# One accumulator bank for value and sum products, a fourth maximum bank and sixteen probability tiles in a fused attention and convolution kernel

**Profile.** One profiled execution on the slowest core, in us unless ns is written; L12 is line 12 of the kernel. 1 busy time (PEld: TensorE's weight loads), 2 busy tenths in 40 slices (PEclk: granted clock), 3 DMA queues, 4 the chain that ended last, 5 costly groups with the idle time before them and its releaser, 6 DMA issues. The chain is left out here.

```text
span 4291.3 us, 82398 instructions
## 1 busy us (share of the span) xinstructions
PE 4042.1 (94%) x20277; PEld 1972.5 (46%) x20277; DVE 3617.7 (84%) x5250; ACT 2450.8 (57%) x4584; POOL 3536.1 (82%) x1552
## 2 busy tenths in 40 slices
PE   7979999999999999999999999999999999877766
PEld 4534444444444444444444444444444444333322
DVE  3379999999899999998999999999999999377988
ACT  1216666666566666665666666666666666524344
POOL 3439999999889999998899999999999999846566
PEclk9959999999999999999999999999999999988888
DMA  6931100110011001100110011001100000030201
GB/s 194 284 85 39 40 20 21 41 40 20 20 41 40 20 21 41 40 20 21 41 40 20 21 41 40 20 21 41 40 20 21 21 20 17 7 94 15 74 20 39
DMA packets 213798, 184.92 MB, mean 43 GB/s; under 512 B 115986, under 2 KB 140740, under 8 KB 213316
## 3 DMA queue, kind: packets, MB, share of 16 engines
q1 hardware_dynamic: 213508, 181.74, 15.8%
HBM read 122.10 MB, written 59.24 MB: 42 GB/s over the span
## 5 line engine op out<-in xcount | busy, mean ns | idle before, releaser
L759 ACT ACTIVATE prob<-st 128x512 f32<-128x512 f32 x4096 | 2154.3, 602 | 1307.3 <-PE st L624 1049.1
L817 DVE TENSOR_REDUCE block_max<-mx 128x1 f32<-128x512 f32 x4096 | 2562.8, 683 | 340.7 <-PE mx L631 327.3
L488 POOL TENSOR_TENSOR prob_sum<-prob_sum,prob 128x1024 f32<-128x1024 f32 x768 | 1928.8, 2511 | 126.9 <-POOL prob_sum L488 95.3
L631 PE MATMUL mx<-keys,max_queries 96*128 96x512 f32 x4096 | 1647.9, 426 | 38.0 <-DMA keys<-k_scratch 27.6
L624 PE MATMUL st<-queries,keys 97*128 97x512 f32 x4096 | 1576.2, 411 | 1.4 <-ACT prob L759 1.3
L488 POOL TENSOR_TENSOR prob_sum<-prob 128x1024 f32<-128x1024 f32 x448 | 1066.8, 2381 | 251.9 <-ACT prob L759 251.9
L631 PEld LDWEIGHTS mx<-keys,max_queries 96*128 96x128 f32 x4096 | 778.4, 191 | 733.3 <-DVE block_max L817 562.5
L643 PE MATMUL acc<-prob,values 128*32 128x512 f32 x8192 | 1038.7, 602 | 0.0
L624 PEld LDWEIGHTS st<-queries,keys 97*128 97x128 f32 x4096 | 777.8, 190 | 520.7 <-ACT prob L759 283.6
L1200 POOL TENSOR_TENSOR conv<-conv,weighted_pixels 128x512 f32<-128x512 f32 x192 | 315.4, 1674 | 204.9 <-DVE conv L1258 121.3
L643 PEld LDWEIGHTS acc<-prob,values 128*32 128x32 f32 x8192 | 194.6, 109 | 426.9 <-issue 226.4
(11 more groups left out here) (122 smaller groups left out, 1426.9 us busy)
## 6 DMA issues: line engine op xcount, KB each, us to landing
max_queries<-q_scratch SPq DMA_DIRECT2D x384, 64.0 KB, 1.9
queries<-q_scratch SPq DMA_DIRECT2D x384, 64.0 KB, 1.9
keys<-k_scratch SPq DMA_DIRECT2D x168, 128.0 KB, 2.5
x<-in_x SPq DMA_DIRECT2D x18, 512.0 KB, 4.2
q_scratch<-high SPq DMA_DIRECT2D x32, 256.0 KB, 4.2
k_scratch<-high SPq DMA_DIRECT2D x16, 512.0 KB, 4.9
q_scratch<-low SPq DMA_DIRECT2D x32, 256.0 KB, 5.0
k_scratch<-low SPq DMA_DIRECT2D x16, 512.0 KB, 5.0
```

The source lines that it names most:

```text
L488: ops.tensor_tensor(psum[k][:, :, :], a[:, :, :], prob[(first + i) % RING][:, :, :], ALU.add).then_inc(added[own], 1)
L631: nc.tensor.matmul(mx[bank(j, p)][:, :], qm[p][:, h, ns * P:(ns + 1) * P], kk[gp][0:SPLIT, h, blk * CH:(blk + 1) * CH], start=True, stop=T ...
L759: nc.scalar.activation(prob[s % RING][:, h, :], st[bank(i, p)][:, :], ACT.Exp).then_inc(exp_done, 1)
L817: nc.vector.tensor_reduce(bmax[p][:, j // MB, j % MB:j % MB + 1], mx[bank(j, p)][:, :], AX.X, ALU.max).then_inc(mx_taken, 1)
```

**Starting point.**

| | before |
|---|---|
| time, median of 3 runs (us) | 4298.28 (4297.22 to 4299.57) |
| profiled execution, its own time (us) | 4293.3 |
| its span (us) | 4291.3 |
| TensorE busy | 4042.1 us, 94% |
| VectorE busy | 3617.7 us, 84% |
| GpSimd busy | 3536.1 us, 82% |
| ScalarE busy | 2450.8 us, 57% |

**Task.**

```python
# x: (2, 256, 64, 64); layer 0
m = resize(mask, (B, 1, H, W), method='bilinear')
q = proj(Wq, bq) / sqrt(hd);  k = proj(Wk, bk);  v = proj(Wv, bv)      # (16, 4096, 32) each
attn = softmax(einsum('bnd,bmd->bnm', q, k), axis=-1)
fuse = einsum('bnm,bmd->bnd', attn, v)
hybrid = conv1x1(concat([x, fuse], axis=1), Wf, bf)
x = hybrid * m + x * (1.0 - m)
# layer 1
edge = relu(bn(dwconv3x3(x, edge_w), ...))
att = sigmoid(relu(mean(x, axis=(2, 3)) @ fc1_w.T) @ fc2_w.T)
out = einsum('bchw,oc->bohw', concat([x * att, edge], axis=1), fusion_w) + fusion_b
out = dwconv3x3(bn(out, ...), deform_w)
out = bn(einsum('bchw,oc->bohw', out, balance_w) + balance_b, ...)
return out * x
```

**Patch.** In attention, value and sum products share one PSUM bank: after a unit's value products ScalarE copies both halves out, the sum products then use the same bank, and ScalarE copies them out whole. The halves of the numerator are added by VectorE from the two copies; those of the denominator are added behind their way through memory, in the column layout. The bank that comes free is a fourth for maximum blocks. The ring has 16 tiles in place of 8, and `ORDER` and the constants of the schedule are new. For the memory of the ring, four weights of the image stage are stored to DRAM in the projection stage and loaded again at the start of the image stage, and the first image's mask is upsampled at the start of the image stage, not at the end of the projections.

```diff
-RING = 8
-ORDER = ("msmsmsVmsmsmsmsVsmsmsmsmsmVmsmsmsmsmsVVVsmsmsmssmsmsmsVVsmmsmssSVsmssmmsVV"
-         "mssmsmmssmsmSmssmsmmVmssmsmmVmsmssmmVmmsmssmSmsmsmsmVmssmsmmVSsmsmsmsSsmsms")
-SCORES_AHEAD = 13
-BLOCKS_AHEAD = 29
-TAKE_NUM, TAKE_DEN, INVERT = 24, 32, 40
-ADD_AFTER = [43, 51, 54]
-NUM_AFTER, DEN_AFTER = 6, 13
-SCALE_AFTER = 4
+MAX_BANKS = 4
+RING = 16
+ORDER = ("ssmsmmsmmssmVsmsmsmsmsmsmsmsmsVVmsmsmsmsmsmsmsmsVVVsmssmmsmsVVmsssVVVVsmms"
+         "msmmssmsVmsmssmmsmsmsmsmVmssmmsmsmsmsmVVmsmmsmsmsmsmsSSSmsmssmmsmsmsmsmsSSm")
+SCORES_AHEAD = 20
+BLOCKS_AHEAD = 40
+TAKE_NUM, TAKE_DEN, INVERT = 29, 38, 50
+ADD_AFTER = [58, 62, 62]
+NUM_AFTER, DEN_AFTER = 5, 22
+SCALE_AFTER = 1
...
-        mx = [ctx.enter_context(nc.psum_tensor(f"mx{i}", [P, CH], F32)) for i in range(BANKS)]
+        mx = [ctx.enter_context(nc.psum_tensor(f"mx{i}", [P, CH], F32)) for i in range(MAX_BANKS)]
         acc = ctx.enter_context(nc.psum_tensor("acc", [P, CH], F32))
-        dacc = ctx.enter_context(nc.psum_tensor("dacc", [P, CH], F32))
...
             def max_block(v, p, gp, j):
-                pe.wait_ge(mx_taken, bank_free(v, j, p, MAXMM * v + BANKS - MAXMM))
+                pe.wait_ge(mx_taken, MAXMM * v + j + 1)
...
             def values(u, gp, q):
                 if q == 0:
-                    pe.wait_ge(num_ready, u + 1)
+                    pe.wait_ge(den_ready, u + 1)
...
             def sums(u, i):
                 if i == 0:
-                    pe.wait_ge(den_ready, u + 1)
+                    pe.wait_ge(num_out, 2 * (u + 1))
...
-                        mm = nc.tensor.matmul(dacc[HD * n:HD * (n + 1), :], ones[:, :], src[a][:, h, :],
+                        mm = nc.tensor.matmul(acc[HD * n:HD * (n + 1), :], ones[:, :], src[a][:, h, :],
...
-            def num_half_out(v):
+            def copy_num(v):
                 act.wait_ge(num_ready, v + 1)
                 act.wait_ge(v_done, QUADS * (v + 2))
-                nc.scalar.copy(num_even[:, :], acc[0:2 * HD, :]).then_inc(num_half, 1)
-
-            def den_half_out(v):
-                act.wait_ge(den_ready, v + 1)
+                for a in range(2):
+                    nc.scalar.copy(num_part[a][:, :], acc[2 * HD * a:2 * HD * (a + 1), :]).then_inc(num_out, 1)
+
+            def copy_den(v):
+                act.wait_ge(den_stored, 16 * (v + 1))
                 act.wait_ge(sums_done, SUMS * (v + 2))
-                nc.scalar.copy(den_even[:, :], dacc[0:2 * HD, :]).then_inc(den_half, 1)
+                nc.scalar.copy(den[:, :], acc[:, :]).then_inc(den_ready, 1)
...
             def take_num(v):
-                dve.wait_ge(num_half, v + 1)
+                dve.wait_ge(num_out, 2 * (v + 1))
                 dve.wait_ge(fuse_ready, v + 1)
-                nc.vector.tensor_tensor(num[:, :], acc[2 * HD:4 * HD, :], num_even[:, :], ALU.add).then_inc(num_ready, 1)
-
-            def take_den(v):
-                dve.wait_ge(den_half, v + 1)
-                dve.wait_ge(den_stored, 16 * (v + 1))
-                nc.vector.tensor_tensor(den[:, :], dacc[2 * HD:4 * HD, :], den_even[:, :], ALU.add).then_inc(den_ready, 1)
+                nc.vector.tensor_tensor(num[:, :], num_part[0][:, :], num_part[1][:, :], ALU.add).then_inc(num_ready, 1)
 
             def invert(v):
                 dve.wait_ge(dcol_loaded, 16 * (v + 1))
-                nc.vector.reciprocal(rcol[:, :], dcol[:, :]).then_inc(rcol_ready, 1)
+                nc.vector.tensor_tensor(dsum[:, :], dcol[:, 0, :], dcol[:, 1, :], ALU.add).then_inc(dsum_ready, 1)
+                dve.wait_ge(dsum_ready, v + 1)
+                nc.vector.reciprocal(rcol[:, :], dsum[:, :]).then_inc(rcol_ready, 1)
...
 # projection stage
-            sp.dma_start(small[0][:, :, :].rearrange("p h w -> p (h w)"),
-                         dram["mask"].rearrange("b a h w -> (b a) (h w)")[0:1, :].broadcast_to((P, 1024))
-                         ).then_inc(mask_loaded, 16)
+            for w in IMAGE_WEIGHTS:
+                sp.dma_start(scratch[w][:, :], flat(keep[w])).then_inc(put_away, 16)
...
-            dve.wait_ge(mask_loaded, 16)
-            upsample(nc, dve, small, keep["mask"], mstep, 0)
-            dve.wait_ge(mstep, NM)
...
 # image stage
-            for p in range(2):
-                load(0, p, p)
+            sp.dma_start(flat(late["wf"]), scratch["wf"][:, :]).then_inc(weights_back, 16)
+            load(0, 0, 0)
+            load_mask(0)
+            load(0, 1, 1)
+            for w in IMAGE_WEIGHTS[1:]:
+                sp.dma_start(flat(late[w]), scratch[w][:, :]).then_inc(weights_back, 16)
...
+            pe.wait_ge(weights_back, 16 * len(IMAGE_WEIGHTS))
             for p in range(2):
                 mix(0, p, p, 0)
...
-            dve.sem_inc(mstep, NM)
+            dve.wait_ge(mask_loaded, 16)
+            upsample(nc, dve, small, mask, mstep, 0)
```

More of the change, by code:

```diff
@@ L42 @@
 NORMS = [("edge", None), ("bn1", "fusion_b"), ("bn2", "balance_b")]
+IMAGE_WEIGHTS = ["wf", "fu", "ba", "diag"]
 WEIGHTS = [("wq", CT, CT), ("wk", CT, CT), ("wv", CT, CT), ("wf", CT, 2 * CT), ("fu", CT, 2 * CT), ("ba", CT, CT)]
@@ L174, in _, with flat @@
                 take(i)
+def flat(t):
+    if len(t.shape) == 3:
+        return t[:, :, :].rearrange("p a b -> p (a b)")
+    return t[:, :, :, :].rearrange("p a b c -> p (a b c)")
 def upsample(nc, dve, small, mask, step, before):
@@ L217, in project_phase @@
         v1 = [sb(f"v1{p}", [P, HEADS, NSUB, HD]) for p in range(2)]
-        small = [sb("first_m32", [P, 32, 32]), sb("first_q32", [P, 32, 32]), sb("first_m64", [P, 32, WW])]
         pq = [ctx.enter_context(nc.psum_tensor(f"pq{k}", [P, CH], F32)) for k in range(4)]
@@ L229, in project_phase @@
         v_copied = sem("v_copied")
-        mask_loaded = sem("small_mask_loaded")
-        mstep = sem("first_mask_step")
+        put_away = sem("image_weights_stored")
         qk_stored = [sem(f"qk_stored{p}") for p in range(2)]
@@ L290, in _ @@
                 sp.wait_ge(x_loaded[p], 16 * (STEPS // 2 + 1))
+            sp.wait_ge(put_away, 16 * len(IMAGE_WEIGHTS))
         @block.tensor
@@ L425, in attention_phase @@
         warm = sb("exp_warm", [P, 1])
-        num_even = sb("num_even", [2 * HD, CH])
-        den_even = sb("den_even", [2 * HD, CH])
+        num_part = [sb(f"num_part{a}", [2 * HD, CH]) for a in range(2)]
         num = sb("num", [2 * HD, CH])
-        den = sb("den", [2 * HD, CH])
-        dcol = sb("den_col", [P, 2 * CH // P])
+        den = sb("den", [P, CH])
+        dcol = sb("den_col", [P, 2, 2 * CH // P])
+        dsum = sb("den_sum", [P, 2 * CH // P])
         rcol = sb("rec_col", [P, 2 * CH // P])
@@ L452, in attention_phase @@
         row_loaded = sem("max_row_loaded")
-        num_half = sem("num_half_ready")
-        den_half = sem("den_half_ready")
+        num_out = sem("num_parts_copied")
         num_ready = sem("num_ready")
@@ L458, in attention_phase @@
         dcol_loaded = sem("den_col_loaded")
+        dsum_ready = sem("den_sum_ready")
         rcol_ready = sem("rec_col_ready")
@@ L470, in attention_phase, with bank_free @@
         bank = lambda i, p: (i + p) % BANKS
-        def bank_free(unit, i, p, earlier):
+        def bank_free(unit, i, p):
             if i >= BANKS:
-                return earlier + (TILES + i - BANKS + 1)
-            return earlier + (max(k for k in range(TILES) if bank(k, 1 - p) == bank(i, p)) + 1)
+                return TILES * unit + (TILES + i - BANKS + 1)
+            return TILES * unit + (max(k for k in range(TILES) if bank(k, 1 - p) == bank(i, p)) + 1)
         def add(engine, ops, u, k, i):
@@ L536, in normalize @@
                 sp.wait_ge(den_ready, v + 2)
-                sp.dma_start(row.rearrange("a (h n) -> (a h) n", h=2), den[0:HD + 1:HD, :]).then_inc(den_stored, 16)
+                sp.dma_start(row.rearrange("a (i n) -> (a i) n", i=4), den[0:P:HD, :]).then_inc(den_stored, 16)
                 sp.wait_ge(den_stored, 16 * (v + 2))
-                sp.dma_start(dcol[:, :], row.rearrange("a (p k) -> (a p) k", p=P)).then_inc(dcol_loaded, 16)
+                sp.dma_start(dcol[:, :, :], row.rearrange("a (e p k) -> (a p) e k", e=2, p=P)).then_inc(dcol_loaded, 16)
                 sp.wait_ge(rcol_ready, v + 1)
@@ L619, in score @@
             def score(u, p, gp, i):
-                pe.wait_ge(exp_done, bank_free(u, i, p, TILES * u))
+                pe.wait_ge(exp_done, bank_free(u, i, p))
                 s, h = i // 2, i % 2
@@ L627, in max_block @@
             def max_block(v, p, gp, j):
-                pe.wait_ge(mx_taken, bank_free(v, j, p, MAXMM * v + BANKS - MAXMM))
+                pe.wait_ge(mx_taken, MAXMM * v + j + 1)
                 hn, blk = j // MB, j % MB
                 h, ns = hn // NSUB, hn % NSUB
-                nc.tensor.matmul(mx[bank(j, p)][:, :], qm[p][:, h, ns * P:(ns + 1) * P],
+                nc.tensor.matmul(mx[j % MAX_BANKS][:, :], qm[p][:, h, ns * P:(ns + 1) * P],
```

(61 more changed lines are left out.)

**Outcome.** Run time stayed within half a per cent, down by 0.23%.

| | before | after |
|---|---|---|
| time, median of 9 runs each (us) | 4298.01 (4292.05 to 4299.57) | 4287.48 (4278.34 to 4293.75) |
| ratio, with its 95% interval | | 0.9977 (0.9967 to 0.9987) |
| profiled execution, its own time (us) | 4293.3 | 4291.95 |
| its span (us) | 4291.3 | 4290.1 |
| TensorE, VectorE, GpSimd, ScalarE busy (us) | 4042, 3618, 3536, 2451 | 3981, 3702, 3565, 2476 |

What follows compares the result with a forecast made beforehand. TensorE was taken to bound attention, four fifths of the span. From 4298 us, 106 less for fewer switches, plus 16 for new stalls and 7 for returning weights, gave 4215 us, range 4170 to 4265.

Steps and rivals of the forecast that it cites:

- TensorE bounds attention, and the gain is five switches into and out of runs of products fewer a unit, 106 us: Attention: same 21 products in 10 runs, not 15, cut TensorE's unit by 1.65 us, 106 us over 64 units.
- VectorE at 48.4 us a unit lies below, and it loses one sum: Attention: VectorE, 48.4 us a unit and one sum fewer, stays below TensorE's new 51.3 us and does not bind.
- 0.25 us a unit for new stalls, 16 us: Attention: allowance given back for new stalls in the new order, 0.25 us a unit, 16 us in all.
- The opposite case: Attention: GpSimd's late sums and accumulator copies hold TensorE 2 us more per unit; time near 4320 us; slower given 0.09.
- The edges, 7 us for the weights that return: Before the image stage: 1.5 MB of weights return at 237 GB/s, about 7 us; moved upsampling a few us either way.

**Why the prediction was wrong: the new order's gain is real, and VectorE's waits behind GpSimd took it back.**

The main cause: the new order saves TensorE 1.64 us a unit, 105 us over 64 units, but new stalls (what TensorE takes beyond the prices of its matmuls) of 1.38 us a unit, 88 us, take most of it back, and the ends of attention the other 17. The stalls come mainly from VectorE's additions with both operands in SBUF, which wait while a GpSimd instruction runs: those that began while GpSimd ran nothing always took their bare time (1.2 us for a probability tile), those that began during a GpSimd instruction 3.1 to 3.9 us in the mean. With these additions replaced by one-operand reductions of constant length (one group of four probability tiles then missing in the sums), the kernel took 4198.92 us, 89 us less than the changed kernel's 4287.48; TensorE's stalls fell from 2.24 to 0.72 us a unit.

Point by point:

- *TensorE bounds attention, and the gain is five switches into and out of runs of products fewer a unit, 106 us.* This holds as a price of work: by the starts of the weight loads a unit's work went from 53.04 to 51.40 us. Where VectorE's waits were taken away, units of 51.5 us alternated with units of 52.2 to 52.6.
- *VectorE at 48.4 us a unit lies below, and it loses one sum.* This step failed. VectorE rose to 50.1 us a unit (1462 us in 29.18 units). It lost no sum: the sum of the denominator's halves became a sum of two columns of 8, and both sums now read both operands from SBUF. The old ones read one from PSUM and took 0.693 us every time; the new ones took 0.70 to 2.61 us (mean 1.80) and 0.16 to 2.37 us (mean 0.72). Written as reductions over one operand they took a constant 1.23 and 0.16 us, and this alone brought the time from 4287 to 4249 us.
- *0.25 us a unit for new stalls, 16 us.* This is the term that was mis-sized: it was 1.38 us a unit, 88 us. A busy share of about 90% was taken as slack. It is slack on average; but an addition that waits 1 to 3 us leaves the four maximum banks full, and TensorE then waits for VectorE to take one. In the old order the same additions also waited (2.95 and 2.03 us in the median, against a bare 1.2), but TensorE's stalls there were small: cut to an eighth of the columns, which took 2.3 to 2.4 us of VectorE's time out of a unit in either kernel, they gave back 13 us in the old kernel and 31 us in the new one. Why the new order feels it more was not tested; its additions lie closer together (behind blocks 58, 62 and 62, where the old order had 43, 51 and 54), and it asks for maximum blocks in longer runs of alternating matmuls.
- *The opposite case: GpSimd's late sums and the accumulator's copies hold TensorE.* Not this. With GpSimd's scaling moved later its wait for the reciprocals vanished, it idled 4.2 us a unit elsewhere, and the kernel got slower (4388 us): VectorE's additions fell at other moments of GpSimd's, and TensorE's stalls behind VectorE rose. The shared accumulator itself cost little within a unit: TensorE's stall ahead of the sum products is 0.16 us a unit, and the one ahead of the next value products 0.19 in the mean and none in the median.
- *The edges, 7 us for the weights that return.* The weights took 8.8 us, near the forecast. A second term stood at nothing: in the last unit the way from the last value product to the last store takes 8.0 us more, as GpSimd's last addition ends 13.7 us after that product and not 5.3.

About a third of the added stalls has another source: ScalarE loses 0.6 to 1.2 us whenever its loop over two units turns, which the new order lets through to TensorE (0.48 us a unit, 31 us) and the old one did not, though ScalarE's pause between two units was about as much longer at a turn there (1.8 to 2.2 us against 1.2). That it is the loop's turn was shown by a loop over four units, where the stall came at every fourth unit; there it was longer, and the time did not fall. Why a turn takes so long is open. The shares of VectorE and of the turn do not add up exactly, since a stall removed in one place shifts the others.

The exclusive wait itself is what the Trainium skill, page "SBUF — State Buffer", section "SBUF: two separate sides", describes: a VectorE operation with two SBUF inputs and a GpSimd operation that reads SBUF lock each other out for the whole instruction. This case's traces agree: a VectorE sum of two columns of 8 numbers, bare 0.16 us, took up to 2.37 us, about the length of GpSimd's additions (2.4 us), and GpSimd's additions took 3.1 to 3.4 us where VectorE's came between, while one-operand reductions and sums with a PSUM operand kept their length within 4%. In one thing the traces go further: the wait can last longer than the running instruction, as an addition cut to an eighth of its columns mostly sat through two GpSimd instructions in a row (48 of 54 first additions).

**What to carry to other kernels.**

When a change moves an operand of VectorE from PSUM to SBUF, look at what GpSimd does at that time: a row whose shortest and longest times differ by a factor of ten for one shape, as here 0.16 and 2.37 us, holds waits that the profile counts as work. Before a busy share is read as slack, find the longest run in which the engine must keep up and the longest single thing that it does there. If a sum must have both operands in SBUF beside a busy GpSimd, a reduction over one operand is worth a try: here two such edits, with every sum still computed, brought 39 us, nearly four times what the whole change had brought. And price the end of the last unit by itself: what the order hides inside a unit shows there, 8.0 us here.

**What was not expected of the hardware.**

- An addition of 128 by 128 numbers that needs 0.27 us took 3.25 us in the median: longer than one GpSimd addition (2.4 us). In the timeline VectorE's addition began during GpSimd's scaling (1.28 us) and also sat through the addition that followed without a gap; it ended in the 0.16 us that GpSimd waited between two additions that depend on each other.
- The two engines fall into step: moving one GpSimd instruction turned VectorE's sum of two columns of 8 numbers from 0.16 to 2.37 us, varying, into 2.04 us in nearly every unit.
- A turn of ScalarE's loop cost TensorE 0.6 to 1.2 us with a body of two units, and 1.2 to 1.4 us with a body of four.
